# Layer-norm moments of a feed-forward phase: from VectorE's aggregation to a chain of GpSimd operations, and the normalisation one step later

## What was changed

VectorE's aggregation to mean and variance, and its wait for its own statistics, go away. GpSimd waits for the raw statistics of all four tiles (mean and summed squares of two halves of each row) and forms the moments with six small operations, each behind the one before, ahead of the power. The normalisation moves from steps 11 to 14 to steps 12 to 15. Two constants are filled at the start.

```diff
-    NORM_AT = 11
+    NORM_AT = 12
...
             def deviation(n):
-                pool.wait_ge(stats_done, (n + -1).count(TILES, TILES))
-                nc.gpsimd.tensor_tensor(veps[:, :], mv[:, :, 1], weights["ln_eps"][:, 0:TILES], ALU.add).then_inc(veps_done, 1)
-                pool.wait_ge(veps_done, (n + -1).count(1, 1))
+                LINKS = 6
+                links = [0]
+
+                def link(ins):
+                    links[0] += 1
+                    ins.then_inc(moment_link, 1)
+                    pool.wait_ge(moment_link, (n + -1).count(LINKS, links[0]))
+
+                pool.wait_ge(stats_raw, (n + -1).count(TILES, TILES))
+                link(nc.gpsimd.tensor_tensor(sums[:, :, :], stats[:, :, 1:3], stats[:, :, 4:6], ALU.add))
+                link(nc.gpsimd.tensor_tensor(mv[:, :, :], sums[:, :, :], weights["of_halves"][:, :, :], ALU.mult))
+                link(nc.gpsimd.tensor_tensor(half_gap[:, :], stats[:, :, 1], mv[:, :, 0], ALU.subtract))
+                link(nc.gpsimd.tensor_tensor(half_gap[:, :], half_gap[:, :], half_gap[:, :], ALU.mult))
+                link(nc.gpsimd.tensor_tensor(veps[:, :], half_gap[:, :], mv[:, :, 1], ALU.add))
+                link(nc.gpsimd.tensor_tensor(veps[:, :], veps[:, :], weights["ln_eps"][:, 0:TILES], ALU.add))
                 nc.gpsimd.tensor_tensor(rstd[:, :], veps[:, :], minus_half[:, 0:TILES], ALU.pow).then_inc(rstd_done, 1)
...
-            def tile_moments(j):
-                nc.vector.bn_aggr(mv[:, j], stats[:, j]).then_inc(stats_done, 1)
...
-            def next_statistics(n, j):
-                tile_stats(n + 1, j)
-                dve.wait_ge(stats_raw, j + 1)
-                tile_moments(j)
...
-                    moments_of = stats_at.index(j - 1) if stats_ahead and j - 1 in stats_at else None
-                    if moments_of is not None:
-                        dve.wait_ge(stats_raw, (n + 1).count(TILES, moments_of + 1))
                     dve.wait_ge(h_hi_done, n.count(FT, j + 1))
...
-                    if moments_of is not None:
-                        tile_moments(moments_of)
...
+                for i, value in enumerate((0.5, 1.0 / D)):
+                    nc.gpsimd.memset(weights["of_halves"][:, :, i], value).then_inc(filled_done, 1)
```

More of the change, by code:

```diff
@@ L194, in ffn_phase @@
         mv = sb("mv", [P, TILES, 2])
+        sums, half_gap = sb("sums", [P, TILES, 2]), sb("half_gap", [P, TILES])
         veps = sb("veps", [P, TILES])
@@ L203, in ffn_phase @@
         loaded = [sem("loaded0"), sem("loaded1")]
-        stats_raw, stats_done, veps_done, rstd_done = sem("stats_raw"), sem("stats_done"), sem("veps_done"), sem("rstd_done")
+        stats_raw, moment_link, rstd_done = sem("stats_raw"), sem("moment_link"), sem("rstd_done")
         xn_done, xb_done, squares_moved = sem("xn_done"), sem("xb_done"), sem("squares_moved")
@@ L299, in deviation @@
             def deviation(n):
-                pool.wait_ge(stats_done, (n + -1).count(TILES, TILES))
-                nc.gpsimd.tensor_tensor(veps[:, :], mv[:, :, 1], weights["ln_eps"][:, 0:TILES], ALU.add).then_inc(veps_done, 1)
-                pool.wait_ge(veps_done, (n + -1).count(1, 1))
+                LINKS = 6
[11 more added lines that the diff above has]
+                link(nc.gpsimd.tensor_tensor(veps[:, :], veps[:, :], weights["ln_eps"][:, 0:TILES], ALU.add))
+                assert links[0] == LINKS
                 nc.gpsimd.tensor_tensor(rstd[:, :], veps[:, :], minus_half[:, 0:TILES], ALU.pow).then_inc(rstd_done, 1)
@@ L435, in front @@
                     if t == 1:
-                        next_statistics(n, 0)
+                        tile_stats(n + 1, 0)
                 if split_here:
                     staging.low(dve, 1)
-                next_statistics(n, 1)
+                tile_stats(n + 1, 1)
                 p_evac(n)
@@ L442, in front @@
                     staging.low(dve, 2)
-                next_statistics(n, 2)
-            def next_statistics(n, j):
-                tile_stats(n + 1, j)
-                dve.wait_ge(stats_raw, j + 1)
-                tile_moments(j)
+                tile_stats(n + 1, 2)
             def step(n, number, first, ahead, stats_ahead):
@@ L461, in step @@
                     if number == 0 and j == 0:
-                        next_statistics(n, TILES - 1)
-                    if moments_of is not None:
-                        tile_moments(moments_of)
+                        tile_stats(n + 1, TILES - 1)
                     if stats_ahead and j in stats_at:
@@ L1545, in macaron_kernel @@
         x_first, first_mv, first_stats = sb("x_first", [P, 4, D]), sb("first_mv", [P, 4, 2]), sb("first_stats", [P, 4, 6])
+        weights["of_halves"] = sb("of_halves", [P, 4, 2])
         first_veps, first_rstd = sb("first_veps", [P, 4]), sb("first_rstd", [P, 4])
@@ L1575, in _ @@
                     pool.dma_start(weights[k][:, :], d).then_inc(scaled_loaded if k in TO_SCALE else early_loaded, 16)
-                pool.wait_ge(filled_done, len(filled))
+                pool.wait_ge(filled_done, len(filled) + 2)
                 to_ffn1.deviation(nc, pool)
@@ L1582, in _ @@
                     staging.load(act, i)
-                act.wait_ge(filled_done, len(filled))
+                act.wait_ge(filled_done, len(filled) + 2)
                 ask_for_table(ACT.Gelu_apprx_tanh)
```

## The computation

```python
x = x + 0.5 * ffn(layernorm(x))
x = x + mlstm(layernorm(x))
x = x + 0.5 * ffn(layernorm(x))

def layernorm(x):                      # eps = 1e-5
    return (x - mean(x)) / sqrt(var(x) + eps)
def ffn(x):                            # 512 -> 128 -> 2048 -> 128 -> 512
    return (gelu((x @ U1) @ V1 + b1) @ U2) @ V2 + b2
```

## The kernel as it stood

| what | value |
|---|---|
| median time, three runs | 2027.81 us |
| profiled execution, its time | 2030.85 us |
| profiled execution, its span | 2029.0 us |
| TensorE busy | 1976.4 us (97%) |
| VectorE busy | 1688.8 us (83%) |
| ScalarE busy | 1231.4 us (61%) |
| GpSimd busy | 585.4 us (29%) |
| 205 to 256 us, TensorE busy | 50.99 of 51 us, granted clock 1.00 |
| 205 to 256 us, VectorE busy | 43.60 of 51 us |

### Its profile

The page is one execution under the profiler, slowest core; times in us unless marked ns, Lnnn a source line. Parts: engine busy times, 40 slices in busy tenths (PEclk is TensorE's granted clock), DMA queues, the critical chain, the costliest instruction groups (busy, mean ns, idle before and its releaser), DMA issues. The chain is left out here.

```text
span 2029.0 us, 36748 instructions
## 1 busy us (share of the span) xinstructions
PE 1976.4 (97%) x11520; PEld 1679.1 (83%) x11520; DVE 1688.8 (83%) x3301; ACT 1231.4 (61%) x2444; POOL 585.4 (29%) x655
## 2 busy tenths in 40 slices
PE   6999999997999999999999999999997999999998
PEld 4888888886988888888889898888885788888886
DVE  7888888884888888888888888888887888888885
ACT  5888878884544444444535444444443778888776
POOL 3221222201243424242424333342423211222210
PEclk9999999999999999999999999999997999999999
DMA  4544444434565555656564646555563344444431
GB/s 165 128 114 106 117 115 120 105 114 139 159 170 175 151 186 154 183 151 182 160 180 150 176 151 175 163 163 177 152 193 111 89 108 114 114 114 122 104 83 63
DMA packets 339136, 284.00 MB, mean 140 GB/s; under 512 B 246960, under 2 KB 255680, under 8 KB 327184
## 3 DMA queue, kind: packets, MB, share of 16 engines
q1 hardware_dynamic: 333584, 273.55, 48.0%
q10 hardware_dynamic: 5328, 9.52, 1.6%
q0 software_dynamic: 176, 0.34, 0.0%
HBM read 169.83 MB, written 84.15 MB: 125 GB/s over the span
## 5 line engine op out<-in xcount | busy, mean ns | idle before, releaser
L457 DVE TENSOR_TENSOR ffn_h_lo<-ffn_hb,ffn_h_hi 128x512 fp32r<-128x512 f32 x512 | 351.0, 686 | 76.5 <-ACT ffn_h_hi L363 61.5
L359 ACT ACTIVATE ffn_hb<-ffn_hb,w_b 128x512 f32<-128x512 f32 x512 | 336.4, 657 | 56.9 <-PE ffn_hb L502 47.4
L363 ACT ACTIVATE ffn_h_hi<-ffn_hb 128x512 fp32r<-128x512 f32 x512 | 307.0, 600 | 16.3
L903 ACT ACTIVATE cell_wt<-cell_wt,cell_cols 128x128 f32<-128x128 f32 x512 | 159.5, 392 | 27.3 <-DVE cell_wt L1076 27.3
L302 POOL TENSOR_TENSOR ffn_veps<-ffn_mv,ln_eps 128x4 f32<-128x4 f32 x30 | 6.8, 227 | 575.3 <-DVE ffn_mv L388 575.3
L808 POOL TENSOR_TENSOR cell_state_bd<-cell_state,w_head_mask 128x260 f32<-128x260 f32 x126 | 76.8, 631 | 294.1 <-DVE cell_state L1115 261.8
L1270 PE MATMUL cell_wb<-vo_hi,cell_xt_hi 128*128 128x512 f32 x384 | 158.0, 412 | 0.8 <-ACT cell_og L883 0.7
L1272 PE MATMUL cell_wb<-vo_lo,cell_xt_hi 128*128 128x512 f32 x384 | 150.9, 393 | 0.0
L1271 PE MATMUL cell_wb<-vo_hi,cell_xt_lo 128*128 128x512 f32 x384 | 150.0, 391 | 0.0
L1270 PE MATMUL cell_wb<-cell_xt_hi,qk_hi 128*128 128x256 f32 x512 | 142.9, 279 | 0.0
L1272 PE MATMUL cell_wb<-cell_xt_lo,qk_hi 128*128 128x256 f32 x512 | 142.6, 279 | 0.0
(11 more groups left out here) (198 smaller groups left out, 5859.3 us busy)
## 6 DMA issues: line engine op xcount, KB each, us to landing
cell_d_wide<-cell_d_scratch SPq DMA_DIRECT2D x32, 1024.0 KB, 5.3
ffn_moved<-ffn_xn SPq DMA_DIRECT2D x448, 64.0 KB, 2.3
cell_k_stack<-cell_k_scratch SPq DMA_DIRECT2D x96, 256.0 KB, 6.2
cell_q_stack<-cell_q_scratch SPq DMA_DIRECT2D x96, 256.0 KB, 8.2
x_after_ffn<-out_buffer SPq DMA_DIRECT2D x16, 1024.0 KB, 3.8
x_first<-x_after_ffn SPq DMA_DIRECT2D x32, 512.0 KB, 9.3
out_buffer<-x_after_ffn SPq DMA_DIRECT2D x32, 512.0 KB, 4.1
cell_q_scratch<-cell_q_parts SPq DMA_DIRECT2D x32, 512.0 KB, 2.8
```

The lines of the kernel that those rows point to most:

```text
L359: nc.scalar.activation(bank[:, :], bank[:, :], ACT.Gelu_apprx_tanh, bias=b1[:, j:j + 1]).then_inc(gelu_done, 1)
L363: nc.scalar.activation(h_hi[:, j % RING], bank[:, :], ACT.Copy).then_inc(h_hi_done, 1)
L457: nc.vector.tensor_tensor(h_lo[:, j % RING], h_bank[j % RING][:, :], as_f32(h_hi[:, j % RING]), ALU.subtract)\
L903: last = nc.scalar.activation(wt[:, g, j, c], wt[:, g, j, c], ACT.Exp, bias=cols[:, n.parity, c, r:r + 1])
```

## On the chip

The kernel needs nearly the same time, 0.16% more.

The changed kernel takes 2032.02 us (median of 13 runs) against 2028.51 us before (13 runs): ratio 1.0016, 95% interval 1.0009 to 1.0023. It is slower by 3.5 us, where 2022.3 us were forecast.

A forecast was written before the change was run, and what follows sets the result against it. The prediction took TensorE to bound the feed-forward phases. Its terms, 3.8 us for the step-12 wait, 1.2 us for the other wait and 0.5 us for the openings, made 5.5 us, so 2022.3 us, range 2018.5 to 2027.0 us.

The forecast's parts named there:

- TensorE bounds the feed-forward phases, and VectorE's work counts only where TensorE waits for it: Feed-forward phases: 512-column matmuls follow at about 0.23 us; the first phase has 31 held-up weight loads, the second only one.
- Moving the normalisation behind the h_lo of step 12: First feed-forward phase: the normalisation at step 11 delays the next h_lo; moving it saves 0.27 us in some 14 blocks, 3.8 us.
- The other wait: First phase, one step before step 12: a subtraction stretched to 1.27 us; a third of this wait was counted, 1.2 us.
- The additions start from 0.3 us earlier to 0.3 us later: GpSimd's bias additions: six operations take 1.7 us and the power 1.02 us, but start about 1.3 us earlier.
- The two phase openings: Starts of both feed-forward phases, where two aggregations stand ahead of the first products: about 0.5 us gained.
- The strongest way to the other side: GpSimd's six operations take 0.5 us each, additions end 1.2 us later, 26 blocks delayed: about 2034 us; chance of slower 0.04.

## Review

### Why the prediction was wrong: right about the waits, without a term for the addresses

The main cause of the slower time is an address. The change adds a constant of 32 bytes per partition, which moves all later tiles by 32 bytes, and with them the cell's tiles made from x against the weights in qk and vo, with which TensorE multiplies them. One unused tile of 32 bytes at that place in the kernel before, with no other difference, took 2038.11 us against 2028.08 us (ratio 1.0051, 1.0034 to 1.0068). The change with two small tiles packed into one slot, so that every matmul operand stands where it stood, took 2021.61 us (ratio 0.9971, 0.9959 to 0.9982). The change brings 6.5 us and its shift costs 10.0 us: 3.5 us slower, as measured (2032.02 against 2028.51 us).

Point by point:

- "TensorE bounds the feed-forward phases, and VectorE's work counts only where TensorE waits for it": right. VectorE lost 27.5 us of work; the change without its shift gained 6.5 us.
- "Moving the normalisation behind the h_lo of step 12 frees a wait of 0.27 us in some 14 blocks, 3.8 us": right. With the normalisation moved and nothing else, the kernel took 2024.41 us, 3.7 us less than 2028.08 us, and the wait of that weight load shrank from 0.43 to 0.16 us. With the whole change it is gone: the two matmuls start 0.22 us apart, where it had been 0.40 us.
- "The other wait comes from the subtraction that GpSimd's bias additions hold up": right in kind. With the additions ended at 233.65 us the subtraction started at 233.66 us and took 0.65 us; before, it started while they ran, took 1.27 us and ended 0.55 us behind them. The Trainium skill says in "SBUF — State Buffer", section "Who interferes with whom", that a VectorE instruction with two SBUF inputs contends with a GpSimd instruction that reads SBUF; the trace agrees, 1.27 against 0.65 us.
- "The additions start from 0.3 us earlier to 0.3 us later", worked out from the start and the length of GpSimd's new chain: mis-sized, since it left out what the additions wait for. Counted from the block's first h_lo the additions started 9.53 us behind it (219.03 to 228.56) where it had been 10.28 us (222.26 to 232.54): 0.75 us earlier. In both kernels they started 0.08 us behind the end of VectorE's last residual sum, which itself came 0.75 us earlier (9.52 to 8.77 us behind the first h_lo), while GpSimd, before, had been done with the power 0.47 us ahead of the additions. After the change the power and the sum end almost together (228.46 and 228.48 us). I put the earlier sum down to the aggregations and waits that VectorE lost; no run isolated them. The term stood at 1.2 us, a third of the possible. The first phase, 439.9 us from first to last h product, took 436.4 us with the later normalisation alone and 432.3 us with the whole change without its shift: 4.1 us more.
- "The two phase openings give about 0.5 us": not seen. Without the shift the second phase took 441.4 us from first to last h product, against 440.7 us before, and the first began at 24.3 us, against 23.5 us.
- "5.5 us in all, so 2022.3 us": without the shift the kernel came to 2021.61 us, 6.5 us less. That this lies so near is in part luck: the normalisation's term was right, the other wait's too small and the openings' not there. The step that failed is the silent one: the sum has no term for the new tile's place, and so takes it that the code which the change doesn't touch keeps its speed. The cell's 256-column matmuls went from 114.9 to 118.8 ns apart, and the cell from 1019 to 1028 us, at a granted clock of 1.00 before and after and with TensorE busy for at least 959 of 960 us.
- "The strongest way to the other side is a slower GpSimd chain": wrong. The six operations took 0.20 us each, 0.28 us apart, as estimated. Without the shift no loss is left to explain; that this case's 2034 us lies near the measured time is chance.

That the place relative to other tiles counts, and not the address by itself, is shown by a run with the unused 32 bytes ahead of all tiles: weights and the cell's tiles shifted together, and the time was 2028.48 us (ratio 1.0003, 0.9994 to 1.0013). That it is the distance between a matmul's two operands is likely rather than shown: of the 0.32 us by which a step of the cell is longer with the unused tile behind qk and vo than with it ahead of all tiles, 0.30 us fall on the products with qk and vo, whose operands shifted against each other, and 0.02 us on those of cell_out with cell_hot, whose operands shifted together. Why the distance matters, and which distances are good, was not tried.

### What to carry to other kernels

A new tile moves all tiles made after it. Where TensorE is the bound, put small new tiles into a free slot or behind all matmul operands, and compare the pitch of matmuls in code that the change doesn't touch, before believing a loss or a gain of half a per cent. Shift the old kernel by the same bytes to tell the two apart: here a change that is worth 6.5 us looked like a loss of 3.5 us.

### What the runs showed of the hardware

- The pitch of matmuls in a row, at a granted clock of 1.00 (2.4 GHz), changed when the moving tile was shifted by 32 bytes in SBUF against the stationary one: 113.7 against 118.3 ns for 256 columns. The Trainium skill gives for the isolated gap in "TensorE: Matmul & The Clock Gate", section "Back-to-back issue gap", N/2.4 + 2.5 ns, which makes an estimate of 109.2 ns for 256 columns; the trace shows more in both placements.
- Not every such shift costs. The second feed-forward phase, whose weights stand in qk and vo too, ran at a mean pitch of 233 ns for 512 columns with the shift and without it, against 227 ns in the first phase; whether its two placements are both slow ones, or something else slows it, was not looked into.
- A GpSimd operation on 4 or 8 elements per partition took 0.20 us in the timeline of the first phase, and 0.28 us from one to the next that waits for it; the power on 4 elements took 1.02 us.
